# A compressed interaction network over 39 embedding tables: the first group's small tables looked up on chip, unread transposes, and later slots

**Trace summary.** One profiled execution on the slowest core, in us unless ns is written; L12 is line 12 of the kernel. 1 busy time (PEld: TensorE's weight loads), 2 busy tenths in 40 slices (PEclk: granted clock), 3 DMA queues, 4 the chain that ended last, 5 costly groups with the idle time before them and its releaser, 6 DMA issues.

```text
span 1339.4 us, 22686 instructions
## 1 busy us (share of the span) xinstructions
PE 1255.2 (94%) x5973; PEld 1017.8 (76%) x5973; DVE 1146.2 (86%) x3615; ACT 808.7 (60%) x2493; POOL 990.8 (74%) x978
## 2 busy tenths in 40 slices
PE   0399999999999999999999999999999999999998
PEld 0267777767888788787888778887887878888886
DVE  4299999988889988998889988898899988899970
ACT  3156666666566755666566765667556665666543
POOL 7788788877888688886887878786888855555640
PEclk9999999999999999999999999999999999999999
DMA  8331132203222132212312132221312123120201
GB/s 254 87 88 52 32 90 56 61 19 83 61 55 52 20 87 56 63 37 46 86 43 59 25 83 59 53 57 20 88 54 62 39 44 85 40 55 25 36 1 16
DMA packets 106443, 77.89 MB, mean 58 GB/s; under 512 B 52535, under 2 KB 79161, under 8 KB 106237
## 3 DMA queue, kind: packets, MB, share of 16 engines
q1 hardware_dynamic: 95066, 71.31, 21.1%
q0 software_dynamic: 9984, 2.58, 2.1%
q10 hardware_dynamic: 1264, 2.56, 0.6%
HBM read 15.84 MB, written 5.74 MB: 16 GB/s over the span
## 4 chain that ended last, share of the span: by engine, by line
PE 75%; DVE 8%; POOL 8%; ACT 5%; issue 4%; DMA 0%; ACTq 0%; DVEq 0%; POOLq 0%
PE u_ps L525 50%; PE x_ps L500 9%; PE post_ps L553 5%; DVE parts L838 5%; PE post_ps L545 4%; POOL xg L420 4%; POOL parts L311 3%; PE post_ps L563 2%; ACT parts L728 2%; DVE z_ps L760 1%; PE post_ps L571 1%; DVE z_lo L751 1%; ACT xp L634 1%; PE post_ps L468 1%; PE u_ps L545 1%
## 5 line engine op out<-in xcount | busy, mean ns | idle before, releaser
L838 DVE SCALAR_TENSOR_TENSOR parts<-u_ps,xp,parts 128x128 f32<-128x128 f32 x2816 | 777.9, 343 | 66.8 <-PE u_ps L525 58.0
L728 ACT ACTIVATE parts<-u_ps,xp 128x128 f32<-128x128 f32 x1920 | 552.9, 373 | 385.8 <-PE u_ps L525 376.8
L311 POOL TENSOR_TENSOR parts<-parts 128x1024 f32<-128x1024 f32 x508 | 621.7, 1224 | 206.4 <-DVE parts L838 91.7
L525 PE MATMUL u_ps<-w_hi,x_hi 128*128 128x512 f32 (+1 forms) x1280 | 558.0, 436 | 9.1 <-DVE parts L838 5.5
L525 PE MATMUL u_ps<-w_hi,x_lo 128*128 128x512 f32 (+1 forms) x1280 | 496.1, 388 | 0.0
L525 PE MATMUL u_ps<-w_lo,x_hi 128*128 128x512 f32 (+1 forms) x1280 | 495.1, 387 | 0.0
L420 POOL DMA_INDIRECT xg<-tbl,ids_all x312 | 297.2, 952 | 90.5 <-issue 67.2
L525 PEld LDWEIGHTS u_ps<-w_hi,x_hi 128*128 128x128 f32 x1280 | 241.6, 189 | 76.2 <-DVE parts L838 27.3
L525 PEld LDWEIGHTS u_ps<-w_hi,x_lo 128*128 128x128 f32 x1280 | 240.2, 188 | 49.1
L525 PEld LDWEIGHTS u_ps<-w_lo,x_hi 128*128 128x128 f32 x1280 | 242.2, 189 | 39.6
L662 ACT ACTIVATE z_hi<-z_ps 117x512 fp32r<-117x512 f32 (+1 forms) x217 | 131.5, 606 | 65.9 <-DVE z_ps L760 61.8
(11 more groups left out here) (70 smaller groups left out, 586.9 us busy)
## 6 DMA issues: line engine op xcount, KB each, us to landing
x_rot<-xt SPq DMA_DIRECT2D x620, 78.0 KB
x2r<-x SPq DMA_DIRECT2D x256, 32.0 KB
xg<-tbl,ids_all POOLq DMA_INDIRECT x312
w_twice<-L_rec_f SPq DMA_DIRECT2D x4, 760.5 KB
x_rows<-xp SPq DMA_DIRECT2D x8, 320.0 KB, 3.9
blk<-x_rows SPq DMA_DIRECT2D x128, 20.0 KB
wt_sb<-W_top SPq DMA_DIRECT2D x1, 768.0 KB, 13.9
x<-w_twice SPq DMA_DIRECT2D x4, 136.5 KB
```

The costliest lines, as they stand in the source:

```text
L311: eng.tensor_tensor(s[:, to:to + count], s[:, to:to + count], s[:, of:of + count], ALU.add).then_inc(add_step, 1)
L525: last = pe.matmul(out, x1[:, q % 2, r * P:(r + 1) * P], w[:, cols], start=(k == 0), stop=(k == 2))
L728: act.activation(parts[:, i % 2, features_of(True, i, u) + k, :], u_ps[s % RING][:, k * M:(k + 1) * M], ACT.Copy, scale=xp[:, j % 2, i, f: ...
L838: dve.scalar_tensor_tensor(acc, prod, x0, acc, ALU.mult, ALU.add).then_inc(dve_part, 1)
```

**Starting point.**

| | before |
|---|---|
| time, median of 3 runs | 1340.39 us (1339.99 to 1340.5) |
| the profiled execution | 1341.19 us, span 1339.4 us |
| TensorE (PE) busy | 1255.2 us, 94% |
| VectorE (DVE) busy | 1146.2 us, 86% |
| ScalarE (ACT) busy | 808.7 us, 60% |
| GpSimd (POOL) busy | 990.8 us, 74% |
| chain that ended last | PE 75%, DVE 8%, POOL 8%, ACT 5%, issue 4% |

**Task.**

```python
# ids (1024, 39); 39 tables of 1000 to 125000 rows x 16 floats; six have 1000 rows, twelve 1250
e = stack([tbl_f[ids[:, f]] for f in range(39)], axis=1)          # (1024, 39, 16)
x0 = xk = e; outs = []
for W in (f0, f1, f2):                                             # 39*39, 128*39, 128*39 rows x 128
    z = einsum('bfd,bgd->bfgd', x0, xk).reshape(b, f * g, d)
    xk = einsum('bpd,pm->bmd', z, W)
    outs.append(xk)
z = sum(concatenate(outs, axis=1), axis=-1)                        # (1024, 384)
h = maximum(concatenate([z, dense_ctx], axis=1) @ W_top1 + b_top1, 0)
h = maximum(h @ W_top2 + b_top2, 0)
y = h @ W_top3                                                     # (1024, 1)
```

**Modification.** The rows that the first group takes from the 18 tables of at most 1250 rows are no longer gathered. Each such table is loaded whole as 125 rows of 8 or 10 table rows; VectorE makes a one-hot of the row number, TensorE transposes it and multiplies it with the table, and VectorE masks and reduces the one table row out of 8 or 10. TensorE executes 28 transposes of the identity, which nothing reads, before the first quad's transposes. The buffers of w2, parts and blk serve as scratch, so that w2 is loaded later, and blk is zeroed by ScalarE in four slots of the first group in place of VectorE at the start. The scratch of w0 is written with 58 in place of 78 blocks, TensorE waits for v_prep later, and the slots of what follows layer 1 move. The diff, cut:

```diff
...
+SMALL_ROWS, SMALL_PER = 125, 10
+PICK, TURN = 3, 4
 ALL_QUADS = GROUPS * QUADS
...
-DT_SLOT = 19
-P2_SLOT = [29 + 4 * t for t in range(NBLK)]
-S2_SLOT, S2_PER_SLOT = 108, 1
-MLP1_SLOT = (153, 157, 161, 165)
-MLP2_SLOT = (170, 173)
-MLP3_SLOT = 176
+DT_SLOT = 21
+P2_SLOT = [29 + 15 * t // 4 for t in range(NBLK)]
+S2_SLOT, S2_PER_SLOT = 110, 1
+MLP1_SLOT = (156, 159, 162, 165)
+MLP2_SLOT = (171, 174)
+MLP3_SLOT = 179
 LATE = MLP3_SLOT + 2 - SLOTS
-XP_SLOT = [82 + 4 * q for q in range(QUADS)]
-XP_T_SLOT = (93, 105, 149, SLOTS + 25)
+XP_SLOT = [86 + 4 * q for q in range(QUADS)]
+XP_T_SLOT = (95, 105, 152, SLOTS + 25)
 XT_AFTER = 2
-LAST_HALF_SLOT, Y_SLOT, DENSE_SLOT, HALF_SLOT, BLOCKS_SLOT = 11, 21, 22, 96, 112
+LAST_HALF_SLOT, Y_SLOT, DENSE_SLOT, HALF_SLOT, BLOCKS_SLOT = 11, 23, 24, 96, 112
+UNREAD = 28
+ZERO_SLOT = (52, 62, 72, 82)
 GATHER_TILES = GATHER_LAST + TILES - GATHER_FROM
...
+        small = sorted((f for f in range(F) if tables[f].shape[0] <= SMALL_ROWS * SMALL_PER), key=lambda f: tables[f].shape[0])
+        per = [tables[f].shape[0] // SMALL_ROWS for f in small]
+        assert all(tables[f].shape[0] == SMALL_ROWS * q for f, q in zip(small, per)) and len(small) % PICK == 0
+        assert all(len(set(per[k:k + PICK])) == 1 for k in range(0, len(small), PICK))
+        large = [f for f in range(F) if f not in small]
...
+        w2_flat, parts_flat, blk_flat = (t[:].rearrange(f"g {a} {b} -> g ({a} {b})") for t, a, b in
+                                         ((w2_sb, "f", "m"), (parts.rearrange("p a s m -> p a (s m)"), "a", "n"), (blk, "t", "n")))
+        widths = [q * D + 1 for q in per]
+        block_of = [w2_flat[0:SMALL_ROWS, sum(widths[:i]):sum(widths[:i + 1])] for i in range(len(small))]
+        def scratch(flat, sizes):
+            at, out = 0, []
+            for n in sizes:
+                out.append(flat[:, at:at + n])
+                at += n
+            return out
+        n_small = len(small)
+        onehot, ids_f, first_row, q_mask, picked_q, q_no, *row_nos = scratch(
+            parts_flat, (n_small * SMALL_ROWS, F, PICK, PICK * SMALL_PER, PICK * SMALL_PER * D, SMALL_PER) +
+            (SMALL_ROWS + 1,) * len(set(per)))
+        row_no = dict(zip(sorted(set(per)), row_nos))
+        not_before, onehot_t = scratch(blk_flat, (n_small * (SMALL_ROWS + 1), n_small * P))
+        onehot = onehot.rearrange("p (i r) -> p i r", r=SMALL_ROWS)
+        not_before = not_before.rearrange("p (i r) -> p i r", r=SMALL_ROWS + 1)
+        onehot_t = onehot_t[0:SMALL_ROWS]
...
         gathered = sem("gathered")
+        small_in = [sem(f"small_in{k}") for k in range(len(small) // PICK)]
+        counted = sem("counted")
+        onehot_step = sem("onehot_step")
+        onehot_turned = sem("onehot_turned")
+        onehot_copied = sem("onehot_copied")
+        block_ready = sem("block_ready")
+        pick_step = sem("pick_step")
         x0_rows_in = sem("x0_rows_in")
...
         first_banks = (*u_ps, z_ps)
+        small_banks = (a_ps, z_ps, x1_ps, post_ps)
+        TURNS, PICKS = -(-n_small // TURN), n_small // PICK
+        PICK_STEPS = 2 + 2 * PICK
...
+        def x0_is_gathered(eng, g):
+            eng.wait_ge(gathered, 16 * (F * (g + 1) - n_small))
+            if g == 0:
+                eng.wait_ge(pick_step, PICKS * PICK_STEPS)
+        def load_small(eng, which):
+            for i in which:
+                f, q = small[i], per[i]
+                eng.dma_start(block_of[i][:, 0:q * D], tables[f].rearrange("(r q) d -> r (q d)", q=q)).then_inc(small_in[i // PICK], 16)
...
             sp.dma_start(ident[:], c_ident).then_inc(ident_in, 16)
+            load_small(sp, range(0, n_small, 2))
                 src = w0.rearrange("(g f) m -> f g m" if mirrored else "(f g) m -> f g m", g=F)
-                for twice in range(2):
-                    sp.dma_start(w0_twice[mirrored, :, F * twice:F * (twice + 1), :], src).then_inc(w0_in, 16)
+                for first, n in ((0, F), (F, ROT - 1)):
+                    sp.dma_start(w0_twice[mirrored, :, first:first + n, :], src[:, 0:n, :]).then_inc(w0_in, 16)
             sp.wait_ge(w0_in, 16 * 4)
...
             sp.dma_start(ids_all[:, 1:GROUPS, :], ids[P:B, :].rearrange("(j p) f -> p j f", p=P)).then_inc(ids_in, 16)
-            sp.dma_start(w2_sb[:], w2.rearrange("(f g) m -> g f m", g=M)).then_inc(w2_in, 16)
             sp.wait_ge(zeroed, 3)
...
                 xp_is_ready(sp, g)
+                if g == 0:
+                    sp.wait_ge(blk_zeroed, len(ZERO_SLOT))
                 reach(sp, blk_in, BLK * 2 * 16 * g)
...
                 rotate(1, c)
-            sp.wait_ge(blk_zeroed, 1)
+            sp.wait_ge(block_ready, PICKS)
+            sp.dma_start(w2_sb[:], w2.rearrange("(f g) m -> g f m", g=M)).then_inc(w2_in, 16)
             for j in range(GROUPS):
...
                     xp_is_ready(pool, g - 1)
-                for f in range(first, last):
+                for f in range(first, last) if g else large:
                     pool.indirect_dma_start(xg[:, D * f:D * (f + 1)], None, tables[f],
...
+            for q in row_no:
+                pool.iota(row_no[q], [[q, SMALL_ROWS + 1]], base=0, channel_multiplier=0,
+                          allow_small_or_imprecise_dtypes=True).then_inc(counted, 1)
+                i, n, w = per.index(q), per.count(q), q * D + 1
+                at = sum(widths[:i])
+                pool.iota(w2_flat[0:SMALL_ROWS, at:at + n * w].rearrange("p (i w) -> p i w", w=w)[:, :, w - 1], [[0, n]], base=0,
+                          channel_multiplier=q, allow_small_or_imprecise_dtypes=True).then_inc(counted, 1)
+            pool.iota(q_no, [[1, SMALL_PER]], base=0, channel_multiplier=0,
+                      allow_small_or_imprecise_dtypes=True).then_inc(counted, 1)
             pool.wait_ge(ids0_in, 16)
             gathers(0, 0, F)
-            pool.wait_ge(gathered, 16 * F)
+            x0_is_gathered(pool, 0)
             for q in range(1, QUADS):
...
+            def bank_is_seen(n):
+                if 0 <= n - len(small_banks) < TURNS:
+                    pe.wait_ge(onehot_copied, n - len(small_banks) + 1)
+                elif n >= len(small_banks):
+                    pe.wait_ge(pick_step, (n - len(small_banks) - TURNS) * PICK_STEPS + 2 + PICK)
+            def look_up():
+                pe.wait_ge(onehot_step, n_small + 2)
+                for n in range(TURNS):
+                    bank_is_seen(n)
+                    for k, i in enumerate(range(TURN * n, min(n_small, TURN * (n + 1)))):
+                        last = pe.transpose(small_banks[n % len(small_banks)][0:SMALL_ROWS, k * P:(k + 1) * P], onehot[:, i, :], ident[:])
+                    last.then_inc(onehot_turned, 1)
+                pe.wait_ge(counted, 2 * len(row_no) + 1)
+                for n in range(PICKS):
+                    bank_is_seen(TURNS + n)
+                    pe.wait_ge(onehot_copied, (PICK * n + PICK - 1) // TURN + 1)
+                    pe.wait_ge(small_in[n], 16 * PICK)
+                    for k, i in enumerate(range(PICK * n, PICK * (n + 1))):
+                        w = widths[i]
+                        last = pe.matmul(small_banks[(TURNS + n) % len(small_banks)][:, k * w:(k + 1) * w],
+                                         onehot_t[:, i * P:(i + 1) * P], block_of[i], start=True, stop=True)
+                    last.then_inc(block_ready, 1)
...
                     if first == 0:
+                        pe.wait_ge(w2_in, 16)
                         pe.wait_ge(p2_copied, NBLK * (g + 1))
...
             pe.wait_ge(ident_in, 16)
-            pe.wait_ge(v_prep, CHUNKS + 2)
+            look_up()
+            pe.wait_ge(pick_step, PICKS * PICK_STEPS)
+            pe.wait_ge(w1_lo_ready, BANKS - 3)
+            for _ in range(UNREAD):
+                pe.transpose(post_ps[:, 0:P], ident[:], ident[:])
             pe.wait_ge(w1_lo_ready, BANKS)
                     transpose_rotated(c)
+                if c == 2:
+                    pe.wait_ge(v_prep, CHUNKS + 2)
                 if c >= 2:
...
             pe.wait_ge(w1_lo_ready, BANKS)
-            pe.wait_ge(w2_in, 16)
             pe.wait_ge(mlp_in, 16 * 6)
...
         def _(act):
+            load_small(act, range(1, n_small, 2))
             act.dma_start(w1_stage, w1.rearrange("(f g) m -> g f m", g=M)).then_inc(w1_in, 16)
-                act.wait_ge(gathered, 16 * F * (g + 1))
+                x0_is_gathered(act, g)
                 reach(act, xt_ready, QUADS * (g - 1))
...
+            for n in range(TURNS):
+                act.wait_ge(onehot_turned, n + 1)
+                first, end = TURN * n, min(n_small, TURN * (n + 1))
+                act.activation(onehot_t[:, first * P:end * P], small_banks[n % len(small_banks)][0:SMALL_ROWS, 0:(end - first) * P],
+                               ACT.Copy).then_inc(onehot_copied, 1)
             act.wait_ge(w1_in, 16)
...
```

(36 more changed lines are left out.)

**Effect.** Run time went down by 1.7%.

The changed kernel takes 1316.36 us (median of 5 runs, 1315.9 to 1317.8) against 1340.39 us beside it: 24.0 us less, a ratio of 0.9825 with a 95% interval of 0.9811 to 0.9838. The forecast was 1322 us, with a range of 1314 to 1331. The profiled execution took 1317.16 us, its span is 1315.4 us.

A forecast was written before the change was run, and what follows sets the result against it. The prediction took TensorE and VectorE as nearly full in the steady part, behind a start bound by GpSimd's serial gathers. Start -15.5, later slots -4, zeroing +1 gave -18.5 us: 1322 us, range 1314 to 1331.

The forecast's parts named there:

- a shorter start moves the end by its own length: Steady part: TensorE and VectorE are both nearly full, so a shorter start moves the end by about its own length.
- the gathers no longer bind the start: Start, GpSimd: taking out 18 gathers at 1.25 us frees 22.5 us; the 21 left land near 31 us.
- the picks do, with weight banks ready behind them: Start: six picks of about 2.1 us end near 27 us; four layer 1 weight banks wait ready, permute at 38.4.
- save 1.5 us by a warm start: Before the first real transposes: unread transposes run while TensorE waits anyway; the warm start saves about 1.5 us.
- the later slots give back 4 us: After layer 1: TensorE waits 4.1, 3.4 and 2.4 us for copies; later slots give back 4 us of these.
- the zeroing on ScalarE costs 1 us: Four zeroing copies on ScalarE: they cost 1 us, the +1 in the sum.
- the start as forecast: Start: layer 1 begins near 53.5 us, 15.5 us earlier, the -15.5 in the sum.

**Why the direction was right and three terms of the sum were off.**

**What made the kernel faster, in numbers.** The forecast was 1322 us (range 1314 to 1331), the kernel took 1316.36 us against 1340.39. Three things made it faster, added from the starts of the groups in the traces before and after. Layer 1 starts at 57.84 us and not at 68.98: 11.1 us. What follows layer 1, at its later slots, no longer makes TensorE wait for ScalarE's copies: about 10 us, since the changed kernel with the old slots took 1326.20 us, 9.8 more than with the new ones, and the kernel before with the new slots alone took 1329.47, 10.5 less than the 1339.93 beside it. And a gap of 3.5 us in GpSimd left a place where it hurt: about 3 us. Look-up and slots, tried apart, add up: the look-up with all that belongs to it at the old slots gave 13.7 us and the slots alone 10.5, together 24.2, against 24.0 for the whole change.

**That a shorter start moves the end by its own length: right.** Apart from group 1, the groups took the same time within 0.6 us after a start at 57.7 us as after one at 69.0 (groups 2 to 6 with the old slots 782.2 and 782.1 us).

**That the gathers no longer bind the start: right. That the picks do, with weight banks ready behind them: wrong.** The prediction had six picks (VectorE's mask and reduce for three tables each) of 2.1 us ending near 27 us, four banks of the layer 1 weights ready by then, the permute (ScalarE's first copy of the rows) at 38.4 us and layer 1 at 53.5. The picks took 2.4 to 3.0 us each, from 14.17 to 30.67 us. But the layer 1 weights landed at 30.25 us and not at 16.88, with no bank ready; the ten went at ScalarE's pace, and the permute came at 44.26 us. It is this landing that set the permute: in the changed kernel with the old slots the weights landed at 28.73 us, the picks ended at 31.41, and the permute came at 42.74, again 14.0 us behind the landing. The table loads are issued ahead of the weights (nine issues took 5.22 us on ScalarE's queue), which moved the issue from 0.81 to 6.30 us; that they also made the transfer itself 7.9 us longer is inferred. The start gave 11.1 us and not 15.5. With the 18 gathers simply left out of the kernel before, layer 1 started at 49.80 us: the look-up costs 8 us of the 19 that its missing gathers free.

**That the unread transposes (28 transposes of the identity that nothing reads) save 1.5 us by a warm start: mechanism right, worth less than can be measured.** The granted clock was at half, the 1.2 GHz level, from 19.5 us and rose to full, 2.4 GHz, at 43.4 us while they ran, and the first twelve transposes took 1.57 us in place of 2.71. But the saving from the permute to layer 1 is 0.9 us (13.6 us against 14.5), it was lost in the changed kernel with the old slots (14.95 us), and without the 28 transposes the kernel took 1316.62 us against 1316.36. The way from the permute to layer 1 took 13.6 us against 16.1 before. Of the 2.5 us, 0.9 are the transposes; about 0.5 are that VectorE's three rotations no longer run beside GpSimd's copies (1.02 us against 2.50), as the kernel before with 18 gathers less had them at 2.48 us and took 15.1 us; and the last 1.0 is not the change's for certain, since the same instructions took 15.3 us in the kernel before with the new slots alone. So up to 0.8 of the 11.1 us of the start can be a difference between executions.

**That the later slots give back 4 us: the step that failed most.** The prediction read three waits of TensorE for ScalarE's copies, of 4.1, 3.4 and 2.4 us, 9.9 us in all, and then gave back only 4 of them without a row as the reason. The slots gave 9.8 to 10.5 us. All three waits vanished in the changed kernel and were back to within 0.1 us when the old slots were put back. One wait of 2.7 us came, so the waits alone make 7.2 us. In groups 2 to 6 TensorE's idle time fell by 5.7 us and their length by 7.3; the rest is in time that the trace counts as busy.

**That the zeroing on ScalarE costs 1 us: not seen.** The four zeroing copies lie in group 0, which took 145.0 us against 144.7, and 144.1 to 144.2 in two other kernels that have them.

**What the prediction did not have at all.** In the kernel before, GpSimd stood still for 3.52 us ahead of its 114th gather, in the seventh tile of group 1. GpSimd's sums were already 11 to 12 us behind the end of their tiles on TensorE there. They are taken from two buffers used in turn, one per tile of about 9.8 us, so little was left; with the gap they came 14.2 us behind, and VectorE waited 4.4 us and ScalarE 3.8 us for them. With 18 gathers less the same gap falls to slot 152 of group 1, where GpSimd is about 7 us behind, and costs nothing. In the two kernels with the gap at slot 67, slots 40 to 80 of group 1 took 40.9 and 40.4 us; in the six without it there 37.6 to 37.9. One of the six had 18 unread gathers more, so as many as before, and GpSimd was 10.1 to 11.8 us behind; it took 37.8.

**How the errors add.** Forecast -15.5 - 4 + 1 = -18.5 us. Measured -11.1 for the start, about -10 for the slots, -3 for the gap, about 0 for the zeroing: -24. A term too large by 4.4 hid part of one too small by 6 and one that was missing, so that the time lay within the range is in part luck: with the start as forecast it would have been about 1312 us, an estimate from these terms.

**What stays open.** What makes the gap is not known. In every kernel it came twice, 113 gathers apart, and the first came 113 gathers after the first gather of all, or, in the two kernels with unread gathers, after the first one behind these; so something in them starts the count anew. That it costs 3 us at slot 67 rests on comparing traces: no run moved the gap alone. Which of the moved slots gives how much of the 10 us was not tried. The permute followed the landing of the layer 1 weights in five traces, but why they landed late is read from the order of the issues alone; a kernel with their load issued first was not tried.

**What to carry to other kernels.**

Waits of the engine that bounds the steady part were the surest gain in this profile: count them in full unless a row says why not. When work is taken off one engine at the start, write down which loads now queue ahead of which, since the replacement can delay a transfer that another chain needs. A periodic gap of an engine cost time only where that engine was already behind by nearly its buffers, so a change in the number of its instructions can move it in or out of such a place.

**What the runs showed of the hardware that was not expected.**

- GpSimd pauses for 3.1 to 4.2 us once in 113 indirect gathers, in every kernel of this study, ahead of a gather that waits for no semaphore.
- One gather of GpSimd took 3.09 us and not 0.95, beside VectorE's subtraction of 2250 elements with two inputs in SBUF (7.25 to 9.75 us in the timeline after). It took 3.09 to 3.10 us in all five kernels that have the subtraction; in the three without it no gather took more than 1.10 us. The section "SBUF: two separate sides" of the Trainium skill's page "SBUF — State Buffer" counts a VectorE operation with two SBUF inputs among those that can hold the shared ports against a GpSimd operation that reads SBUF. The traces fit that, with no run that takes away the subtraction alone.
- The granted clock after a warm-up can be lost again: in the changed kernel with the old slots it rose at 41.5 us while the unread transposes ran; they ended at 42.4, TensorE stood idle for 1.5 us, and with the next transposes under way the clock fell at 44.9 and rose again at 48.3. The twelve transposes took 2.79 us there and not 1.57, and from the permute (42.74 us) to layer 1 (57.69) it took 14.95 us, no less than the 14.5 without them.
